# A graph network on one core: rows gathered once per edge group into a ring of eight places, with the gathers' indices brought by SP from DRAM

**Trace summary.** The page is one execution under the profiler, slowest core; times in us unless marked ns, Lnnn a source line. Parts: engine busy times, 40 slices in busy tenths (PEclk is TensorE's granted clock), DMA queues, the critical chain, the costliest instruction groups (busy, mean ns, idle before and its releaser), DMA issues. The chain is left out here.

```text
span 4644.3 us, 73412 instructions
## 1 busy us (share of the span) xinstructions
PE 3407.2 (73%) x16189; PEld 2736.0 (59%) x16190; DVE 2939.7 (63%) x9296; ACT 1073.4 (23%) x2410; POOL 2822.8 (61%) x2884
## 2 busy tenths in 40 slices
PE   3988888888699965599277731887888788836683
PEld 2766666666577754599166631555555555525583
DVE  5444444444488877455669963666666666677455
ACT  0000000000255533366132210222222222212462
POOL 4777777777444435433037765777777777717342
PEclk8666666666799986799699975667767776655896
DMA  5333333333200013332420001333333333313446
GB/s 182 102 103 102 103 101 103 102 102 103 83 13 14 15 26 106 105 96 91 132 58 3 3 16 37 97 96 97 97 97 97 96 98 96 98 43 115 122 125 207
DMA packets 241037, 404.07 MB, mean 87 GB/s; under 512 B 69697, under 2 KB 168517, under 8 KB 240714
## 3 DMA queue, kind: packets, MB, share of 16 engines
q0 software_dynamic: 115104, 289.59, 21.7%
q1 hardware_dynamic: 115258, 111.85, 8.1%
q10 hardware_dynamic: 10608, 1.88, 0.3%
HBM read 321.53 MB, written 81.07 MB: 87 GB/s over the span
## 5 line engine op out<-in xcount | busy, mean ns | idle before, releaser
L379 POOL DMA_INDIRECT att_rows<-projected,att_picked x880 | 902.0, 1025 | 256.1 <-issue 235.8
L379 POOL DMA_INDIRECT agg_rows<-normed,agg_picked x880 | 853.1, 969 | 256.1 <-issue 235.8
L476 PE MATMUL agg_part<-agg_rows,agg_weighted 128*128 128x256 f32 x1760 | 748.5, 569 | 0.0
L2261 PE MATMUL att_part<-att_rows,att_hot 128*128 128x260 f32 x1760 | 734.3, 560 | 0.3 <-DVE att_rows L2212 0.3
L473 PEld LDWEIGHTS agg_count<-ones_col,agg_hot 128*128 128x128 f32 x1760 | 354.6, 271 | 325.1 <-issue 202.5
L444 DVE TENSOR_TENSOR sums<-sums,agg_part 128x256 f32 x440 | 185.4, 421 | 515.9 <-PE agg_part L476 491.8
L476 PEld LDWEIGHTS agg_part<-agg_rows,agg_weighted 128*128 128x128 f32 x1760 | 454.9, 285 | 60.4
L2261 PEld LDWEIGHTS att_part<-att_rows,att_hot 128*128 128x128 f32 x1760 | 434.3, 273 | 64.3 <-DVE att_rows L2212 1.2
L473 PE MATMUL agg_count<-ones_col,agg_hot 128*128 128x1 f32 x1760 | 343.4, 299 | 165.2 <-DMA agg_rows<-normed,agg_picked 138.6
L2244 PEld LDWEIGHTS att_ps_logit<-att_table,att_hot_turned 128*128 128x128 f32 x880 | 182.9, 258 | 459.1 <-issue 458.9
L1414 POOL DMA_INDIRECT results<-mix_experts_result,mix_experts_result_id x220 | 213.4, 970 | 374.3 <-DVE mix_experts_result L1506 340.5
(11 more groups left out here) (359 smaller groups left out, 7255.8 us busy)
## 6 DMA issues: line engine op xcount, KB each, us to landing
mix_experts_rows<-slots SPq DMA_DIRECT2D x110, 258.0 KB
mix_sum_got<-results SPq DMA_DIRECT2D x28, 896.0 KB
agg_rows<-normed,agg_picked POOLq DMA_INDIRECT x880, 2.7
att_rows<-projected,att_picked POOLq DMA_INDIRECT x880, 2.8
projected<-attention_sums SPq DMA_DIRECT2D x7, 910.0 KB
nodes<-x SPq DMA_DIRECT2D x7, 896.0 KB, 11.7
normed<-nodes SPq DMA_DIRECT2D x7, 896.0 KB, 5.6
conv_x_in<-x SPq DMA_DIRECT2D x49, 128.0 KB, 2.0
```

Of the source, the lines that this page charges most:

```text
L379: pool.indirect_dma_start(rows[:, half * U + u, g, :], None, source, bass.IndirectOffsetOnAxis(picked[:, at, u * GE + g:u * GE + g + 1].bi ...
L476: last_mm = pe.matmul(part[u % 2][:, :], weighted[:, u % HOT, g, :], rows[:, u, g, :], start=(g == 0), stop=(g == GE - 1))
L2261: mm = pe.matmul(part[u % 2][:, :], hot[:, u, g, :].bitcast(F32), rows[:, u, g, :], start=(g == 0), stop=(g == GE - 1))
```

**Timings so far.**

- median of 3 runs: 4648.47 us
- profiled execution, its own time: 4646.07 us
- profiled execution, its span: 4644.3 us
- mean granted TensorE clock: 0.754

**Reference program.**

```python
# layer 0
msg = node[src] * edge_attr[:, None]
deg = jnp.clip(segment_sum(ones_like(edge_attr), dst, N), 1.0)
agg = segment_sum(msg, dst, N) / deg[:, None]
...
# layer 1: 4 heads of 64
h = (x @ W).reshape(N, H, C)
e = leaky_relu(a_src[src] + a_dst[dst], slope=0.2)
p = jnp.exp(e - segment_max(e, dst, N)[dst])
denom = segment_sum(p, dst, N)
out = segment_sum((p / (denom[dst] + 1e-16))[:, :, None] * h[src], dst, N)
```

**Modification.** The source indices and the weights are laid out by group instead of by step, and rows are gathered once per group (391 times) into a ring of eight places. A step's place in the ring and the number of groups that it needs are read from a table: PE reads both in the aggregation; in attention DVE reads both ahead of `add_source` and the place once more in `weigh`. SP passes on which groups are used up (`freed`), and brings the gathers' indices from DRAM, four groups at a time, into a ring of four. In the aggregation ACT scales the gathered rows by the edge weights in place, the weighted one-hot matrix goes, and a column of ones beside the rows takes the place of the separate degree product. In attention the scaled rows go to a ring of their own with four places. `in_turns` is moved within the file and not changed.

```diff
 GE = 2
 NG = EP // (GE * P)
-U = 5
+U = 4
 RING = 2 * U
 SPARE = NT
 HOT = RING // 2
+WRING = 4
 STEPS = -(-(NG + NT - 1) // RING) * RING
...
+            sp.wait_ge(spare_cleared, 2)
+            for k in range(SB):
+                n = min(P, NG - k * P)
+                sp.dma_start(ints[0:n, 0, k, :], src[k * P:k * P + n, :]).then_inc(groups_in, 16)
+                sp.dma_start(rows[0:n, 2, k, :], weight[k * P:k * P + n, :]).then_inc(groups_in, 16)
...
-            for t, table in enumerate(tables):
-                for k in range(SB):
-                    out = ints[:, t, k, :] if t < 2 else rows[:, 2, k, :]
-                    pool.indirect_dma_start(
-                        out, None, table, bass.IndirectOffsetOnAxis(group_id[:, k:k + 1].bitcast(U32), 0)
-                    ).then_inc(rows_in, 16)
...
+            r.mark(dve.tensor_copy(step_rows[:, 0, :], tile_row[0][:, :]))
+            r.mark(dve.tensor_scalar(step_rows[:, 2, :], tile_row[1][:, :], 1.0, None, ALU.add))
+            r.link(dve.tensor_copy(step_group[:, :], tile_row[1][:, :]))
+            dve.tensor_scalar(step_rows[:, 1, :], step_group[:, :], RING - 1, None, ALU.bitwise_and
+                              ).then_inc(tables_ready, 1)
...
-def gather_rows(pool, tables, source, rows, rows_in, picked, picked_ready, gathers_begun, product_ready):
-    src_of = tables.src[:, :, :].rearrange("p s g -> p (s g)")
-    chunks = STEPS // U
-    def pick(at, t):
-        pool.tensor_copy(picked[:, at, :], src_of[:, ds(t * (U * GE), U * GE)]).then_inc(picked_ready, 1)
-    def gather(at, t):
+    def tile_of(self, eng, s):
+        return eng.value_load(self.rows[0:1, 0, ds(s, 1)], min_val=0, max_val=SPARE)
+    def place_of(self, eng, s):
+        return eng.value_load(self.rows[0:1, 1, ds(s, 1)], min_val=0, max_val=RING - 1)
+    def groups_needed(self, eng, s):
+        return eng.value_load(self.rows[0:1, 2, ds(s, 1)], min_val=1, max_val=NG)
+    def steps_until_done(self, eng, g):
+        return eng.value_load(self.group_end[0:1, ds(g, 1)], min_val=1, max_val=STEPS)
+def in_turns(eng, period, head, first, last, tail, body):
+    assert (last - first) % period == 0
+    for j in range(head, first):
+        body(j, j % period)
+def each_group(eng, body, period=RING):
+    in_turns(eng, period, 0, period, NG - NG % period - period, NG, body)
+class Picks:
+    RINGS = 4
+    CHUNKS = -(-NG // U)
+    def __init__(self, st, a):
+        self.a = a
+        self.picked = st.sbuf("picked", [P, self.RINGS, U * GE], I32)
+        self.picked_in = [st.sem(f"picked_in{i}") for i in range(self.RINGS)]
+    def bring(self, sp, t, at):
+        if t >= self.CHUNKS:
+            return
+        src = self.a.group_src_dram.ap().rearrange("p s g -> p (s g)")
+        sp.dma_start(self.picked[:, at, :], src[:, t * (U * GE):(t + 1) * (U * GE)]).then_inc(self.picked_in[at], 16)
+    def bring_first(self, sp):
+        for t in range(self.RINGS - 1):
+            self.bring(sp, t, t)
+    def bring_next(self, sp, g, u):
+        if u % U:
+            return
+        t, columns = u // U + self.RINGS - 1, U * GE
+        if isinstance(g, int):
+            self.bring(sp, g // U + self.RINGS - 1, t % self.RINGS)
+            return
+        src = self.a.group_src_dram.ap().rearrange("p s g -> p (s g)")
+        sp.dma_start(self.picked[:, t % self.RINGS, :], src[:, ds((g + (self.RINGS - 1) * U) * GE, columns)]
+                     ).then_inc(self.picked_in[t % self.RINGS], 16)
+    def wait(self, pool, t, at):
+        pool.wait_ge(self.picked_in[at], (t - at) * (16 // self.RINGS) + 16)
+def gather_rows(pool, picks, source, rows, width, rows_in, gathers_begun, freed):
+    def gather(t, at):
         half, first = at % 2, isinstance(t, int) and t < 2
-        pick((at + 1) % 4, t + 1)
-        pool.wait_ge(picked_ready, t + 1)
+        picks.wait(pool, t, at)
         pool.sem_inc(gathers_begun, 1)
         for u in range(U):
+            if isinstance(t, int) and t * U + u >= NG:
+                continue
             if not first and u % 2 == 0:
-                pool.wait_ge(product_ready, t * U + min(u + 2, U) - RING)
+                pool.wait_ge(freed, t * U + min(u + 2, U) - RING)
                 pool.sem_inc(gathers_begun, 1)
             for g in range(GE):
                 pool.indirect_dma_start(
-                    rows[:, half * U + u, g, :], None, source,
-                    bass.IndirectOffsetOnAxis(picked[:, at, u * GE + g:u * GE + g + 1].bitcast(U32), 0)
+                    rows[:, half * U + u, g, 0:width], None, source,
+                    bass.IndirectOffsetOnAxis(picks.picked[:, at, u * GE + g:u * GE + g + 1].bitcast(U32), 0)
                 ).then_inc(rows_in[half * U + u], 16)
-    pool.wait_ge(tables.loaded, tables.count)
-    pick(0, 0)
-    for t in range(chunks % 4 + 4):
-        gather(t % 4, t)
-    with pool.Fori(chunks % 4 + 4, chunks, 4) as t:
-        for n in range(4):
-            gather((chunks + n) % 4, t + n)
-    pool.wait_ge(picked_ready, chunks + 1)
+    chunks = picks.CHUNKS
+    in_turns(pool, 4, 0, 4, chunks - chunks % 4 - 4, chunks, gather)
+def landed_by(g, u):
+    return (g - u) * (16 * GE // RING) + 16 * GE
...
-        rows = st.sbuf("rows", [P, RING, GE, D])
-        picked = st.sbuf("picked", [P, 4, U * GE], I32)
+        rows = st.sbuf("rows", [P, RING, GE, D + 1])
+        picks = Picks(st, a)
         hot = st.sbuf("hot", [P, HOT, GE, P])
-        weighted = st.sbuf("weighted", [P, HOT, GE, P])
-        part = [st.psum(f"part{i}", [P, D]) for i in range(2)]
-        count = [st.psum(f"count{i}", [P, 1]) for i in range(2)]
+        part = [st.psum(f"part{i}", [P, D + 1]) for i in range(2)]
...
+            picks.bring_first(sp)
             tables.load(sp)
+            sp.wait_ge(tables.loaded, tables.count)
+            def free(g, u):
+                picks.bring_next(sp, g, u)
+                done = tables.steps_until_done(sp, g)
+                sp.wait_ge(product_ready, done)
+                sp.sem_inc(freed, 1)
+            each_group(sp, free, 2 * RING)
         @block.gpsimd
         def _(pool):
-            gather_rows(pool, tables, a.normed_dram.ap(), rows, rows_in, picked, picked_ready, gathers_begun,
-                        product_ready)
+            gather_rows(pool, picks, a.normed_dram.ap(), rows, D, rows_in, gathers_begun, freed)
+        @block.scalar
+        def _(act):
+            def weigh(g, u):
+                act.wait_ge(rows_in[u], landed_by(g, u))
+                for i in range(GE):
+                    x = rows[:, u, i, 0:D]
+                    last = act.activation(x, x, ACT.Copy, scale=tables.weight[:, ds(g, 1), i])
+                last.then_inc(weighted, 1)
+            act.wait_ge(tables.loaded, tables.count)
+            each_group(act, weigh)
         @block.vector
         def _(dve):
+            dve.memset(rows[:, :, :, D:D + 1], 1.0).then_inc(ones_set, 1)
             dve.wait_ge(tables.loaded, tables.count)
             def one_hot(s, u):
-                at = u % HOT
                 d = tables.dst[:, ds(s, 1), :].rearrange("p o g -> p (o g)")
-                w = tables.weight[:, ds(s, 1), :].rearrange("p o g -> p (o g)")
-                dve.tensor_tensor(hot[:, at, :, :], a.columns[:, None, :].to_broadcast([P, GE, P]),
+                dve.tensor_tensor(hot[:, u % HOT, :, :], a.columns[:, None, :].to_broadcast([P, GE, P]),
                                   d[:, :, None].to_broadcast([P, GE, P]), ALU.is_equal).then_inc(hot_ready, 1)
-                dve.wait_ge(hot_ready, s + 1)
-                dve.tensor_tensor(weighted[:, at, :, :], hot[:, at, :, :],
-                                  w[:, :, None].to_broadcast([P, GE, P]), ALU.mult).then_inc(weighted_ready, 1)
             def add(s, u):
-                j = dve.value_load(tables.tile[0:1, ds(s, 1)], min_val=0, max_val=SPARE)
+                j = tables.tile_of(dve, s)
                 dve.wait_ge(product_ready, s + 1)
-                dve.wait_ge(sums_added, 2 * s)
-                total = a.sums[:, ds(j, 1), 0:D].rearrange("p o d -> p (o d)")
-                degree = a.sums[:, ds(j, 1), D:D + 1].rearrange("p o d -> p (o d)")
+                after(dve, sums_added, s)
+                total = a.sums[:, ds(j, 1), 0:D + 1].rearrange("p o d -> p (o d)")
                 dve.tensor_tensor(total, total, part[u % 2][:, :], ALU.add).then_inc(sums_added, 1)
-                dve.tensor_tensor(degree, degree, count[u % 2][:, :], ALU.add).then_inc(sums_added, 1)
             def steps(t, first):
                 for u in range(RING):
                     s = t * RING + u
-                    pe.wait_ge(weighted_ready, s + 1)
-                    pe.wait_ge(rows_in[u], t * (16 * GE) + 16 * GE)
-                    if not (first and u < 2):
-                        pe.wait_ge(sums_added, 2 * s - 2)
+                    place = tables.place_of(pe, s)
+                    needed = tables.groups_needed(pe, s)
```

(152 more changed lines are left out.)

8 lines of the change are left out of this document (4 added, 4 removed).

**After the run.** Slower: a run takes 5.5% more time than it did.

The changed kernel takes 4903.18 us (median of 4 runs, 4901.02 to 4909.85), the kernel before 4647.93 us on the same chip: a ratio of 1.0552, 95% interval 1.0534 to 1.0571. The prediction was 4775 us.

A forecast was written before the change was run, and what follows sets the result against it. The prediction took POOL's gathers to bound both walks before, and DVE's queue to bound attention after. It summed 4648 - 140 (aggregation) + 265 (attention) = 4773 us, and predicted 4775 us, slower, range 4600 to 4940.

The forecast's parts named there:

- POOL and the gathers set both walks before: Both walks, kernel before: POOL sets the pace with two gathers per step; in attention DVE idles 0.76 to 0.85 us a step.
- The aggregation wins 140 us by 98 fewer gathers and no copies of indices: Aggregation: 98 fewer gathers at 1.26 us give 124 us, copies bring it near 145; 140 us taken off.
- Attention's limit becomes DVE's queue: Attention: three more register loads a step in DVE's in-order queue, about 0.6 us each, replace POOL as the limit.
- The third load, between the bending and the weighting: Attention, DVE: this load stands behind the wait for the addition; source addition to weighting goes from 0.71 to about 1.0 us.
- The step becomes 3.3 to 3.4 us, 265 us in all: Attention: each step takes 3.3 to 3.4 us against 2.75 before; over 440 steps about 265 us more.
- the next source addition was put 2.3 us behind the start of the weighting: Attention, DVE: tile load ends 1.0 us after the weighting starts; place and number of groups add 1.2 us.
- The way to the other side: Attention: new loads overlap, so it follows POOL, 1029 us instead of some 1209; kernel near 4320 us; chance of faster 0.18.

**Why the direction was right and the size too small by half.**

The main cause: attention's pace passed from POOL's gathers to DVE's in-order instruction queue, which got three more register loads a step, 1320 in all. Attention grew by 411 us (1214 to 1625), against 141 us won in the aggregation and 5.5 us ahead of it. Four further kernels show it. With 1155 of attention's 1760 loads on DVE replaced by register arithmetic the kernel took 4517 us in place of 4903; with the loads that were left also moved ahead of a wait for DVE's own reduction, 4402; with one load a step doubled, 5186; with half of PE's product left out, 4906, no change. 4517 and 5186 are of one run each; the differences are 283 us and more, and the four runs of the changed kernel lie within 9 us.

- **POOL and the gathers set both walks before.** Right: in the kernel before, DVE waited for rows in 439 of attention's 440 steps, 401 us in all, and in the aggregation POOL's gathers, pauses and copies of indices fill 1130 of 1134.6 us.
- **The aggregation wins 140 us by 98 fewer gathers and no copies of indices.** Right: 141 us. POOL's busy time and pauses, without the 44.4 us ahead of the first gather, are 985 us for 782 gathers, 1.26 us each as before. PE's two loads a step stayed hidden behind POOL; PE was busy 694 of 994 us. The price of the copies is in these rows of the kernel before, attention's and the aggregation's:

```profile
L364 POOL COPY att_picked<-att_step_src 128x10 int32 (+1 forms) x89 | 50.4, 567 | 28.2 <-DMA att_step_tile<-step_tile 27.9
L364 POOL COPY agg_picked<-agg_step_src 128x10 int32 (+1 forms) x89 | 20.4, 230 | 38.8 <-DMA agg_step_weight<-step_weight 38.5
```

- **Attention's limit becomes DVE's queue.** Right: its waits changed from "DMA att_rows" to "issue" (401 us before; 592 us ahead of the source addition and 141 us ahead of the weighting after), and POOL now waits 641 us for free places.
- **The third load, between the bending and the weighting, makes the stretch from source addition to weighting 1.0 us instead of 0.71.** Right: 1.01 us in the trace, and with 385 of these 440 loads left out the kernel took 4779 us, 124 less (one run), 0.32 us a load.
- **The step becomes 3.3 to 3.4 us, 265 us in all.** This step failed: attention grew by 411 us. The step measured 3.67 us on average, by the weighting's first and last start:

```profile
L2305 DVE TENSOR_TENSOR att_weighted<-att_rows,att_weighted x440: 691/692/753, 2733.3 to 4345.9; 128x512 f32<-128x512 f32 x147
```

Two terms of the forecast were wrong in size. First, the next source addition was put 2.3 us behind the start of the weighting, with 0.6 us a load. It came 2.54 us behind it (3502.28 to 3504.82): the tile's load ends 0.9 us behind it, near the 1.0 us of the forecast, but the two loads behind it take 0.7 us each with their address work and check, and the source addition has address work of its own, since its place is now read from a register. An ordinary step is thus 3.55 us, 0.2 us over the forecast, or 88 us over 440 steps. One more load in this row of loads cost 0.65 us. Second, the turn of the loop, once in eight steps, was not in the sum at all. In the kernel before, DVE waited for rows in 439 of 440 steps, so its turn of the loop was hidden behind POOL; now it is on the path:

```profile
3509.40 0.69 DVE L2305 TENSOR_TENSOR att_weighted<-att_rows,att_weighted 128x512 f32<-128x512 f32 x1 [0.30 <-issue]
3510.01 0.16 DVE L2297 TENSOR_TENSOR att_z<-att_z,att_node_logits 128x8 f32<-128x8 f32 x1
...
3513.70 0.69 DVE L2305 TENSOR_TENSOR att_weighted<-att_rows,att_weighted 128x512 f32<-128x512 f32 x1 [0.47 <-issue]
```

That step takes 4.30 us, and so it is in 53 of the 54 turns (4.29 to 4.35 us). The average is 0.12 us above the ordinary step, 53 us in all. The turn makes 41 us of that, 54 times 0.75; the rest comes mainly from two of the other seven steps, which take 3.7 us; why they do stays open. The two terms give 141 of the 146 us that the forecast for attention fell short (265 against 411).

- **The way to the other side, the loads overlapping so that attention follows POOL, at 4320 us.** It did not happen with 1760 loads on DVE, but it was a matter of where the loads stand and how many they are: 4402 us was reached with 605 loads, placed early.

TensorE's mean granted clock in attention was 0.50 in place of 0.70. That is the lower of its two levels, 1.2 GHz, all through the stage, and one step's product took 2.06 us; in the kernel before it took 1.11 us in the steps at the higher level. In both kernels the clock stood at 0.50 ahead of the stage, with PE all but idle; in the kernel before it rose within 20 us of the stage's start, in the changed one it never did (start and end, length, busy us and instructions of PE, PEld, DVE, ACT and POOL, granted clock, DMA share, GB/s; the first row is of the kernel before, the other two of the changed one):

```profile
2880.00:2890.00 10.00, 7.84 (x29) 5.10 (x28) 6.57 (x26) 1.99 (x7) 8.01 (x9) 0.67 0.38 102
```

```profile
2690.00:2723.80 33.80, 0.00 (x0) 0.00 (x0) 16.87 (x14) 1.65 (x2) 6.25 (x7) 0.50 0.02 1
2740.00:2750.00 10.00, 7.42 (x23) 5.09 (x23) 4.81 (x18) 1.78 (x6) 7.60 (x8) 0.50 0.39 102
```

The Trainium skill, "TensorE: Matmul & The Clock Gate", Part 1, names 1.2 GHz as the level of an idle array and 2.4 GHz as that of a busy one. The trace agrees ahead of the stage, where PE did nothing and had 0.50. Inside it, that PE's pauses kept the clock down fits what was seen but was not shown. PE waited for DVE in 438 of 440 steps of the changed kernel (387 us), and in 249 of the kernel before (229 us). With 605 loads in place of 1760, when the same products were done in 1239 us, it waited in 266, and the clock was 0.73. The low clock did not cost time in the changed kernel, as leaving out half of PE's product did not shorten it.

The Trainium skill, "Advanced Engine Details and Errata", Sequencer Loop, says that engine instructions are pushed into a queue of their own, while control instructions start executing in the sequencer's own code. The trace of the changed kernel agrees: DVE's reduction and one-hot matrix start at 3502.97 and 3503.07, between the tile's load (3502.6) and its check (3503.2). They stand ahead of it in the program and ran while it was under way.

**What to carry to other kernels.**

Count the register loads of an in-order queue as work of their own: on DVE they took about 0.7 us each here, unseen in busy time, and what they cost depends on where they stand. One more in a row of loads cost 0.65 us, one that ran partly under work already queued 0.32 us, and moving the loads out from behind a wait for the engine's own result won 116 us over 440 steps. Before a limit is lifted from one engine, sum up the next engine's queue, the turn of the loop too, and read one number where others follow from it by register arithmetic.

**What the runs showed of the hardware that I had not expected.**

- In the changed kernel a load with its address work and its check took 0.7 us of DVE's queue, though the load's own record is 0.3 us long.
- The turn of a loop made a DVE step 0.75 us longer (4.30 against 3.55 us) where DVE's queue set the pace.
- TensorE stayed at 0.50 of its clock through 1625 us in which it was busy 1231 us (76%), and at 0.73 where it was busy 927 of 1239 us (75%). Where DVE kept the weighting's place in a register in place of reading it anew, it was 0.50 with TensorE busy 1228 of 1499 us (82%). The share of busy time, which at the low clock is made of longer instructions, did not tell which level was granted.
